# The routing-weight table's writes and broadcast reads issued by GpSimd instead of SyncE

### What does this kernel compute?

```python
logits = h @ router_w.T
top_vals, top_idx = top_k(softmax(logits), 8)
top_vals = top_vals / top_vals.sum(-1, keepdims=True)
comb = zeros((T, 64)).at[arange(T)[:, None], top_idx].add(top_vals)
def body(acc, (wgu, wd, w_e)):                  # for each of 64 experts
    g, u = split(h @ wgu.T, 2)
    return acc + (silu(g) * u) @ wd.T * w_e[:, None]
out = x + sum_over_experts + sigmoid(h @ shared_gate.T) * shared_expert(h)
```

### Which lines change?

The functions `weights` and `more_weights`, which issue the table's write and its broadcast reads, move from SyncE's program to GpSimd's. SyncE's loop over the chunks no longer stops for them. On GpSimd they stand between low parts: the whole of the first sequence's transfers around the low part of pair 4 and the last LayerNorm's rstd, the whole of the second's ahead of the low part of pair 7. Sizes, addresses and semaphores of the transfers stay as they are.

```diff
             @block.sync
-                def weights(b):
-                    sp.wait_ge(sem["combT_ready"], b + 1)
...
-                    if chunk == ("expert", 6):
-                        weights(0), more_weights(0, 0)
-                    if chunk == ("expert", 7):
-                        more_weights(0, 1)
-                    if chunk == ("expert", 9):
-                        weights(1)
-                    if chunk == ("expert", 12):
-                        more_weights(1, 0)
-                    if chunk == ("expert", 17):
-                        more_weights(1, 1)
             @block.gpsimd
+                def weights(b):
+
+                    pool.wait_ge(sem["combT_ready"], b + 1)
+                    cols = slice(b * P, (b + 1) * P)
+                    nc.gpsimd.dma_start(a["weight_table"][:, cols], s["combT"][:, cols]).then_inc(sem["weights_written"], 16)
+                    pool.wait_ge(sem["weights_written"], 16 * (b + 1))
+                    pool.wait_ge(sem["s_done"], 2 * UNITS)
+                    for j in range(2):
+                        nc.gpsimd.dma_start(s["share"][j * INNER:(j + 1) * INNER, 0:FIRST_SHARES, cols],
+                                     table[j, 0:FIRST_SHARES, cols].partition_broadcast(INNER)).then_inc(share_loaded[b][0], 16)
+
+                def more_weights(b, j):
+
+                    cols, half = slice(b * P, (b + 1) * P), slice(j * INNER, (j + 1) * INNER)
+                    nc.gpsimd.dma_start(s["share"][half, FIRST_SHARES:PAIRS - 1, cols],
+                                 table[j, FIRST_SHARES:PAIRS - 1, cols].partition_broadcast(INNER)).then_inc(share_loaded[b][1], 16)
+                    if j == 0:
+                        nc.gpsimd.dma_start(s["share_last"][half, :, cols], table[j, PAIRS - 1:PAIRS, cols].partition_broadcast(INNER)
+                                     ).then_inc(share_loaded[b][1], 16)
...
-                normalise(16), gate_up_low(3), gate_up_low(4), norm(5)
-
-                for n in range(5, PAIRS):
+                normalise(16), gate_up_low(3), weights(0), gate_up_low(4), norm(5), more_weights(0, 0), more_weights(0, 1)
+                gate_up_low(5), gate_up_low(6), weights(1), more_weights(1, 0), more_weights(1, 1)
+
+                for n in range(7, PAIRS):
                     gate_up_low(n)
```

More of the change, by code:

```diff
@@ L424, in gate_up_low @@
                                             ALU.subtract).then_inc(sem["gu_lo"], 1)
+                table = a["weight_table"].rearrange("(n j) t -> j n t", j=2)
+                def weights(b):
[14 more added lines that the diff above has]
+                                     ).then_inc(share_loaded[b][1], 16)
                 nc.gpsimd.memset(s["neghalf"][:], -0.5).then_inc(sem["consts_set"], 1)
```

### Where does the old version spend its time?

The page is one execution under the profiler, slowest core; times in us unless marked ns, Lnnn a source line. Parts: engine busy times, 40 slices in busy tenths (PEclk is TensorE's granted clock), DMA queues, the critical chain, the costliest instruction groups (busy, mean ns, idle before and its releaser), DMA issues.

```text
span 256.1 us, 4318 instructions; the slowest of 8 cores (241.4 to 256.1 us)
## 1 busy us (share of the span) xinstructions
PE 215.9 (84%) x1481; PEld 201.5 (79%) x1481; DVE 174.0 (68%) x353; ACT 141.9 (55%) x374; POOL 107.6 (42%) x95
## 2 busy tenths in 40 slices
PE   3699799999999999999989696604937959999995
PEld 3599799979998898898968595604927958999994
DVE  1364336899989868988796630606818489999974
ACT  2454764397796766888886203604334356665541
POOL 1378865233435334555555401303323444555330
PEclk9999795999999999999999979765895999999999
DMA  5978775645022000000052468567576874544101
GB/s 133 273 243 231 259 203 171 189 122 189 7 78 82 20 0 4 1 3 0 1 172 81 104 86 178 158 108 196 76 263 98 137 258 130 162 144 123 61 3 41
DMA packets 18431, 30.66 MB, mean 120 GB/s; under 512 B 1510, under 2 KB 10858, under 8 KB 18410
## 3 DMA queue, kind: packets, MB, share of 16 engines
q1 hardware_dynamic: 18122, 30.29, 43.8%
q10 hardware_dynamic: 288, 0.11, 0.3%
HBM read 30.06 MB, written 0.33 MB: 119 GB/s over the span
## 4 chain that ended last, share of the span: by engine, by line
PE 44%; DMA 24%; DVE 17%; SPq 7%; issue 4%; ACT 3%; POOL 1%; DVEq 0%; ACTq 0%
DMA s_stage<-experts 10%; PE bank L91 10%; PE bank L93 9%; PE bank L92 9%; DMA s_stage<-attn 5%; DVE s_innerL L725 5%; DMA weight_table<-s_combT 4%; PE bank L931 4%; DMA s_share<-weight_table 4%; SPq L372 3%; PE bank L1015 3%; PE bank L904 3%; SPq L361 2%; DVE s_act L721 2%; DVE s_wdnL L704 2%
## 5 line engine op out<-in xcount | busy, mean ns | idle before, releaser
L704 DVE TENSOR_TENSOR s_wdnL<-s_stage,s_wdnH 128x256 fp32r<-128x256 f32 x31 | 26.2, 848 | 19.2 <-ACT s_wdnH L510 19.1
L91 PE MATMUL bank<-s_wdnH,s_innerL 128*128 128x256 f32 x62 | 19.7, 317 | 21.4 <-DVE s_innerL L725 21.4
L532 ACT ACTIVATE s_innerH<-s_act 128x256 fp32r<-128x256 f32 x31 | 12.5, 417 | 36.6 <-DVE s_act L721 36.3
L91 PEld LDWEIGHTS bank<-s_wdnH,s_innerL 128*128 128x128 f32 x62 | 12.8, 207 | 23.2 <-DVE s_innerL L725 23.2
L413 POOL TENSOR_TENSOR s_probs<-s_probs,s_rinv 128x512 f32<-128x512 f32 (+1 forms) x17 | 16.9, 998 | 23.5 <-DVE s_rinv L636 23.5
L419 POOL TENSOR_TENSOR s_item_rstd<-s_item_var,s_neghalf 128x4 f32<-128x4 f32 x16 | 16.4, 1023 | 18.1 <-DVE s_item_var L663 17.7
L725 DVE TENSOR_TENSOR s_innerL<-s_act,s_innerH 128x256 fp32r<-128x256 f32 x31 | 21.9, 717 | 2.8 <-ACT s_innerH L532 2.2
L721 DVE TENSOR_TENSOR s_act<-s_act,s_share 128x256 f32<-128x256 f32 x32 | 14.6, 469 | 12.9 <-DMA s_share<-weight_table 12.7
L92 PE MATMUL bank<-s_wdnL,s_innerH 128*128 128x256 f32 x62 | 18.4, 296 | 0.0
L93 PE MATMUL bank<-s_wdnH,s_innerH 128*128 128x256 f32 x62 | 18.3, 295 | 0.0
L461 ACT ACTIVATE s_q<-bank 128x512 f32<-128x512 f32 x16 | 9.5, 595 | 10.2 <-PE bank L93 6.1
(11 more groups left out here) (248 smaller groups left out, 833.7 us busy)
## 6 DMA issues: line engine op xcount, KB each, us to landing
s_stage<-experts SPq DMA_DIRECT2D x33, 384.0 KB, 3.6
s_stage<-attn SPq DMA_DIRECT2D x17, 512.0 KB, 5.3
s_stage<-fold SPq DMA_DIRECT2D x8, 384.0 KB, 3.5
s_share<-weight_table SPq DMA_DIRECT2D x4, 768.0 KB, 15.8
s_share<-weight_table SPq DMA_DIRECT2D x4, 256.0 KB, 7.6
s_X<-x SPq DMA_DIRECT2D x1, 256.0 KB, 3.7
s_stage<-ctx SPq DMA_DIRECT2D x1, 256.0 KB, 4.9
out<-s_X SPq DMA_DIRECT2D x2, 128.0 KB, 1.8
```

The lines of the kernel that those rows point to most:

```text
L91: nc.tensor.matmul(out, ll, rh, start=start, stop=False, skip_group_check=True)
L532: nc.scalar.activation(s["inner"][0][:, n % INNER_RING, :], s["act"][:, n % ACT_RING, :], ACT.Copy).then_inc(sem["inner_hi"], 1)
L704: nc.vector.tensor_tensor(s["wdn"][1][:, n % DN_RING, :], stage(("expert", n))[:, DOWN:WCOLS], f32(s["wdn"][0][:, n % DN_RING, :]), ALU.su ...
```

### How fast was the old version?

| | before |
|---|---|
| median of 3 runs | 259.88 us (255.3, 259.88, 261.57) |
| span of the profiled execution, slowest core | 256.1 us |
| spans of the 8 cores | 241.4 to 256.1 us |
| busy: PE / DVE / ACT / POOL | 84% / 68% / 55% / 42% |
| DMA traffic | 30.66 MB, q1 (SyncE's queue) 30.29 MB |
| share of the chain that ended last | PE 44%, DMA 24%, DVE 17%, SPq 7% |

### Did it help?

The kernel now needs 1.6% more time.

| comparison, on the same chip | changed | before | ratio, 95% interval |
|---|---|---|---|
| first | 260.65 us (20 runs) | 261.52 us (20 runs) | 1.0159 (1.0102 to 1.0217) |
| second | 260.58 us (11 runs) | 260.47 us (22 runs) | 0.9994 (0.9936 to 1.0052) |

The medians are taken over all runs, the ratios over undisturbed runs alone, of which the kernel before has few in the first comparison (only three of its 20 lie within 1.5% of its fastest: 254.11, 255.3 and 257.04 us), so that the first ratio points the other way from its medians.

What follows compares the result with a forecast made beforehand. GpSimd's in-order stream, with two table-write waits and ten broadcast issues, was to delay pair 7 to 183 us; 26 pairs at VectorE's 2.8 us make 73 us, some 10 us finish: 266 us, range 246 to 287 us.

Steps and rivals of the forecast that it cites:

- GpSimd issues a broadcast in 2.5 us (small) or 5.3 us (large): GpSimd's own time per broadcast issue, estimated as a third of SyncE's median landing times, 7.6 and 15.8 us.
- The last LayerNorm's rstd comes 5 us late: On GpSimd, two small issues push pair 4's low part and the rstd to 147.5 us, 5 us late, on the path.
- The second table write lands in about 3 us: On GpSimd after pairs 5 and 6, done at 161.5 us, the second sequence's write was to land at 165 us.
- Pair 7's low part is ready at 183 us and the end follows from it by 83 us: GpSimd's waits and issues delay pair 7 to 183 us; then 73 us for 26 pairs and some 10 us to finish.
- The sum: GpSimd's stream added up: pairs 5 and 6 to 161.5, second write 165, small issues 170, large 181.5, pair 7 183 us.
- the way to the other side: GpSimd issues in about 1 us, pair 7 ready near 168 us, 247 us in all; faster by over 2% had 0.32.
- The weighing could start near 160 us: Expert stage: with a table write of about 2 us and first broadcast of about 5 us, instead of starting at 175.2 us.

### Why was the prediction right in its range and wrong in its mechanism, and what holds the time?

The forecast was 266 us, slower by over 2% at 0.55, with a range of 246 to 287 us. The time, 260.6 us, lies in the range. That the change slows the kernel has only the first comparison for it, 1.0159 (1.0102 to 1.0217), which the second did not find again, 0.9994 (0.9936 to 1.0052); a change within 2%, which is what both show at their centre, had been given 0.13.

**Main cause.** The time did not move because another queue leaves the same large broadcasts (768 KB each) in flight on the same 16 DMA engines at the same moment, beside the second table write and the expert loads that the stage waits for. With the four large broadcasts left out and all else as in the changed kernel, the time is 239.22 us, 0.9241 of the kernel before. With them in, an expert load of 14.5 to 17.7 us stands on the critical chain of every core of the changed kernel, though SyncE's queue holds loads alone; a load lands in 3.2 us in the median. In the kernel before it was one load or two, of 11.1 to 15.7 us each. Its slowest core's chain has these two (start us, us, what):

```profile
176.05 13.74 DMA s_stage<-experts
...
194.54 11.77 DMA s_stage<-experts
```

Stretches of the changed kernel (from:to, its length, PE, PEld, DVE, ACT, POOL busy us, then granted clock, DMA share, GB/s):

```profile
165.00:170.00 5.00, 0.00 (x0) 0.00 (x0) 0.00 (x0) 0.89 (x2) 0.46 (x1) 0.50 0.53 145
...
180.00:185.00 5.00, 4.53 (x31) 4.33 (x29) 1.39 (x4) 0.00 (x0) 0.11 (x1) 0.80 0.93 139
185.00:190.00 5.00, 0.00 (x0) 0.00 (x0) 0.00 (x0) 0.00 (x0) 0.00 (x0) 0.89 1.00 233
```

From 185 to 190 us no engine computes anything and the DMA engines are full: that is the load. From 165 to 170 us TensorE waits for GpSimd, which waits for the table write.

The change gives something and takes something. It gives: on the chains, in the mean of the cores, SyncE's own issues fall from 12.1 us (from 125 us on) to nothing, and the expert loads from 21.9 to 16.0 us. It takes: GpSimd stands still for 8.8 to 13.1 us until the second table write has landed, and pair 7's low part comes 11.4 us later, counted from the rstd of the first sequence's last LayerNorm. With the low parts of pairs 7 and 8 taken ahead of that wait the kernel took 255.74 us (0.9868, 0.9755 to 0.9982). That these two sides cancel is read from the traces; no run takes them apart in full.

Point by point:

- *GpSimd issues a broadcast in 2.5 us (small) or 5.3 us (large).* This was the term that carried the forecast, and it was 3.6 and 5.4 times too large: 0.69 and 0.98 us. It was a third of the time in which SyncE's transfers land, a number that has nothing to do with the issue.
- *The last LayerNorm's rstd comes 5 us late.* It wasn't late: 15.1 us after the one before it in both kernels.
- *The second table write lands in about 3 us.* This step failed in mechanism. It took 9.1 to 13.4 us (7.8 to 12.0 in a second profile), because the first sequence's large broadcasts were in flight. With those issued after it, it took 1.9 us. In the trace of before, the 9.94 us were read as queueing behind expert loads; with the write alone on ScalarE's idle queue and the broadcasts in flight it still took 8.4 to 12.2 us, so standing behind others in one queue isn't needed for it. On SyncE's own queue, with the broadcasts moved behind it, it took 1.4 to 1.5 us. Wherever the broadcasts were not in flight, the expert loads had landed too. The nearest case of a load alone is the first sequence's table write in the kernel before, of the same size: one load ahead of it in SyncE's queue was still in flight, for another 0.4 to 1.1 us, and the write landed in 1.5 us. What several loads in full flight would do to it isn't shown.
- *Pair 7's low part is ready at 183 us and the end follows from it by 83 us.* It was at 173.4 us in the slowest core's trace. Of the 22.8 us between pair 6's low part and pair 7's, GpSimd waited 5.3 us for the table, 13.1 us for its write to land, and issued for 4.4 us. The sum had 21.5 us for this stretch, with the issues too long and the landing too short: the two errors cancel, which is luck. The distance to the end, 85 us, was close by luck: VectorE's pace of 2.8 us per pair was charged from there on, and a load of 15.8 us was not. The same sum for the kernel before would have been 158.6 + 83 = 242 us, against a span of 256.1 us; that check would have shown that pair 7's low part wasn't what the end hung on. With the low parts of pairs 7 and 8 taken ahead of the wait, 14.2 us earlier, the end came only 1.1 to 3.1 us earlier.
- *With issues of about 1 us pair 7 is ready near 168 us, no load stands behind a broadcast, and the time is 247 us* (the way to the other side). The issues were that cheap, but pair 7's low part came at 173.4 us, because of the write, and the loads still landed late beside the broadcasts, now on the DMA engines instead of in the queue. The time stayed at 260.6 us.
- *The weighing could start near 160 us, and this is worth something.* With the large broadcasts behind the second write on GpSimd it starts 9.3 us earlier, and the kernel takes 253.1 us (0.9796). With a like order on SyncE it starts 13 us earlier and the kernel gains nothing (1.0018): SyncE's issues behind the broadcasts take it back, 17.4 us of the chain against 12.1 in the kernel before.

Two things stay open. Why a 33 KB write takes 10 us beside large broadcasts isn't shown, only that the shared queue isn't the reason and that it lands with them: 0.2 to 0.4 us after the last of them on GpSimd's queue, 1.5 us before to 0.4 us after it on ScalarE's. The Trainium skill, page "DMA: Bandwidth & Descriptors", section "Queues, rings and completion order", has each DMA engine go round its queues packet by packet; no run here shows the order within an engine. And the first comparison's 1.0159 was not found again; it rests on few runs of the kernel before, and whether that made it isn't known.

### What carries over to other kernels?

A transfer moved to another engine's queue leaves the queue but not the DMA engines: ask which small transfer that something waits for is in flight together with which large one, and move the large one behind it in time. Here it took both: the other queue alone gave 0.9994, the order alone, on SyncE, 1.0018, the two together 0.9796. Put no wait for a landing into an in-order stream ahead of work that others need (0.9868 with two low parts ahead of it); and before a sum is believed for the changed kernel, make the same sum for the kernel before and see whether it gives the time that is known.

### What did the runs show that was not expected?

- A GpSimd issue of a broadcast of 1536 pieces of 512 B takes 0.95 to 0.99 us, of 512 pieces 0.68 to 0.73 us, of a 32 KB one 0.54 us: three times the pieces cost 0.3 us.
- The same 32 KB broadcast, right behind a large one on SyncE's queue, took 2.1 to 6.6 us to issue in the kernel before, and the issue of an expert load there up to 9.2 us (3.0 us at most in the changed kernel). An issue on a busy queue is itself a cost, and this is what the change takes off SyncE.
- GpSimd's transfers move 4.33 MB in 1280 packets, 3.4 KB each; in all, the kernel has 11,077 packets against 18,431 before, for the same 30.66 MB. The large broadcasts, in larger packets, were no faster: 16.4 against 15.8 us to landing.
- TensorE's clock follows its own standing still. In the changed kernel TensorE does nothing from 165 to 170 us and the granted clock is 0.50, the level of 1.2 GHz. At 195 to 200 us it works without a gap again, and at a mean granted clock of 0.59 it does 28 matmuls; at 200 to 205 us, at the full clock, the level of 2.4 GHz, it does 44. So the stalls cost a little more than their length:

```profile
195.00:200.00 5.00, 5.00 (x28) 5.00 (x28) 4.06 (x9) 3.33 (x9) 2.00 (x2) 0.59 0.61 177
200.00:205.00 5.00, 5.00 (x44) 5.00 (x43) 4.93 (x8) 2.88 (x8) 3.00 (x3) 1.00 0.38 106
```
